# Magnitudes by Abs on ScalarE, both shifts of a pair on VectorE, and the quantised row's transposing transfer issued first

**Profiler page.** How to read it: one execution, slowest core, us unless ns; L and a number is a source line. 1 busy time by engine, 2 the same in 40 slices (tenths; PEclk the granted TensorE clock), 3 DMA queues, 4 the chain that set the end, 5 groups by cost and what they waited for, 6 DMA issues and landing times.

```text
span 197.5 us, 2211 instructions
## 1 busy us (share of the span) xinstructions
PE 133.5 (68%) x695; PEld 72.9 (37%) x703; DVE 155.3 (79%) x264; ACT 72.6 (37%) x97; POOL 135.6 (69%) x165
## 2 busy tenths in 40 slices
PE   0000002535459869895998999999988999999900
PEld 0000002424124354443545545445445455455500
DVE  1599999999966940999969889889889679874551
ACT  2112407886536042464261551641641441240000
POOL 2415694989284968377999989989989844564450
PEclk9999999957555969999999999999999999999975
DMA  6999999998004910223635526536536357625233
GB/s 212 335 395 387 388 387 313 203 207 162 0 0 75 161 33 0 53 63 73 134 106 133 131 93 153 120 88 163 84 107 133 118 121 186 149 63 164 68 145 106
DMA packets 33385, 29.68 MB, mean 150 GB/s; under 512 B 22651, under 2 KB 22907, under 8 KB 33374
## 3 DMA queue, kind: packets, MB, share of 16 engines
q1 hardware_dynamic: 29982, 21.16, 37.1%
q0 software_dynamic: 3392, 8.39, 19.6%
HBM read 19.98 MB, written 4.19 MB: 122 GB/s over the span
## 4 chain that ended last, share of the span: by engine, by line
DVE 41%; POOL 22%; PE 13%; issue 8%; DMA 7%; ACT 7%; SPq 1%; POOLq 0%; DVEq 0%; ACTq 0%
DVE idx L863 5%; DVE sums L853 5%; POOL qx L366 4%; DVE cmax L762 4%; DMA ctx_sb<-in_ctx 4%; DVE magic L616 3%; DVE magic L624 3%; PE scores L912 3%; PE scores L911 3%; PE scores L910 3%; DVE stats L753 3%; POOL qw L366 3%; DVE cmax L677 3%; DVE val L631 3%; POOL x_sb L456 3%
## 5 line engine op out<-in xcount | busy, mean ns | idle before, releaser
L910 PE MATMUL scores<-whi,z2T 128*128 128x512 f16 (+1 forms) x192 | 66.3, 345 | 0.0
L911 PE MATMUL scores<-wlo,z2T 128*128 128x512 f16 (+1 forms) x192 | 66.1, 344 | 0.0
L912 PE MATMUL scores<-whi,z2T 128*128 128x512 f16 (+1 forms) x192 | 66.0, 344 | 0.0
L525 ACT ACTIVATE trans<-x_sb,small 128x512 f32<-128x512 f32 x14 | 10.9, 782 | 61.6 <-POOL small L407 61.6
L449 POOL DMA_INDIRECT z<-in_L_ffn_vector_pool,pool_row x16 | 18.0, 1125 | 14.3 <-DVE pool_row L865 12.3
L910 PEld LDWEIGHTS scores<-whi,z2T 128*128 128x128 f16 x192 | 19.0, 99 | 18.0 <-issue 0.9
L911 PEld LDWEIGHTS scores<-wlo,z2T 128*128 128x128 f16 x192 | 19.0, 99 | 16.9 <-issue 0.3
L912 PEld LDWEIGHTS scores<-whi,z2T 128*128 128x128 f16 x192 | 18.9, 99 | 15.8 <-issue 0.5
L925 PE MATMUL prod<-ident,spread 128*128 128x128 f32 x2 | 0.9, 462 | 33.8 <-DVE spread L689 33.8
L853 DVE CUSTOM_DVE_ANT_0 sums<-scores,gb 128x1251 f32<-128x1251 f32 x15 | 21.8, 1451 | 2.5 <-PE scores L912 2.5
L863 DVE FIND_INDEX8 idx<-top,sums 128x8 uint32<-128x1251 f32 x16 | 23.3, 1455 | 0.0
(11 more groups left out here) (83 smaller groups left out, 209.4 us busy)
## 6 DMA issues: line engine op xcount, KB each, us to landing
ctx_sb<-in_ctx SPq DMA_DIRECT2D x4, 1024.0 KB, 13.2
x_sb<-in_mask_Bx1xS_ff POOLq DMA_DIRECT2D x4, 1024.0 KB, 14.7
out<-x_sb SPq DMA_DIRECT2D x15, 256.0 KB, 2.0
x_sb<-in_x SPq DMA_DIRECT2D x3, 1024.0 KB, 14.0
gate_sb<-in_L_ffn_gate_w SPq DMA_DIRECT2D x1, 1280.0 KB, 15.3
x_sb<-in_x SPq DMA_DIRECT2D x2, 512.0 KB, 3.8
gate_sb<-in_L_ffn_gate_w SPq DMA_DIRECT2D x1, 1024.0 KB, 14.3
gb<-in_L_ffn_gate_b SPq DMA_DIRECT2D x1, 625.5 KB, 13.4
```

The source lines that it names most:

```text
L910: pe.matmul(dst, z2lo[:, par, k, :], whi[:, k, lo:hi], start=k == 0, stop=False)
L911: pe.matmul(dst, z2hi[:, par, k, :], wlo[:, k, lo:hi], start=False, stop=False)
L912: last = pe.matmul(dst, z2hi[:, par, k, :], whi[:, k, lo:hi], start=False, stop=k == KT - 1)
```

**Starting point.**

| what | value |
|---|---|
| time, median of 3 | 199.55 us (198.42 to 199.7) |
| profiled execution: its time, its span | 199.31 us, 197.5 us |
| busy PE / DVE / ACT / POOL | 133.5 / 155.3 / 72.6 / 135.6 us |
| chain that ended last, by engine | DVE 41%, POOL 22%, PE 13%, issue 8%, DMA 7%, ACT 7% |
| granted TensorE clock, mean | 0.92 |

**Reference program.**

```python
def quant(t):                                  # one scale for the whole tensor
    scale = 448.0 / max(max(abs(t)), 1e-12)
    return float8_e4m3(clip(t * scale)) / scale
x = x + einsum('bmk,bkn->bmn', quant(layernorm(x)), quant(ctx)) + mask
h = layernorm(x)
i = argmax(einsum('bsh,vh->bsv', h, gate_w) + gate_b)      # 1251 scores for a row
x = x + where(i == 1250, h, pool[min(i, 1249), 16])
```

**Modification.** ScalarE writes the magnitudes into the magic tile with Abs, ahead of the copy of the values, for all units from the fourth on; VectorE makes the magic number from them in one pass, without the exponent pass, and shifts both tiles of a pair; GpSimd's shift in the main loop is gone; and SyncE issues the quantised row's transposing transfer ahead of the split row's.

```diff
+OFF_EDGE = 1.0 + 1.5 * 2.0 ** -7
...
             def step(n, b, j):                              # SyncE
+                if ahead(n, 5):
+                    transpose_qx(n + 5)
                 if ahead(n, 3):
                     transpose_z2(n + 3)
-                if ahead(n, 5):
-                    transpose_qx(n + 5)
...
                     if h == len(unit) - 1:                  # GpSimd, quantise
                         between()
-                        if step is not None:
-                            pool.wait_ge(shift_pool_done, step + 1)
...
                 pool.wait_ge(magic_done, k + 1)             # GpSimd, shift
+                pool.wait_ge(val_done, k + 1)
...
                     pool.wait_ge(shift_done, n + NFIRST)    # GpSimd, step
-                    if len(unit) == 2:
-                        pool.wait_ge(magic_done, n + NFIRST + 1)
-                        pool.tensor_tensor(val[:, (j + NFIRST) % 2, 1, :], val[:, (j + NFIRST) % 2, 1, :],
-                                           magic[:, (j + NFIRST) % 2, 1, :], ALU.add).then_inc(shift_pool_done, 1)
...
-            def values(unit, slot):                         # ScalarE
+            def values(unit, slot, magnitudes=True):
...
+                    if magnitudes:
+                        act.activation(magic[:, slot, :, :], src[:, t:t + 2, :], ACT.Abs, scale=scale).then_inc(abs_done, 1)
                     last = act.activation(val[:, slot, :, :], src[:, t:t + 2, :], ACT.Copy, scale=scale)
                 else:
+                    if magnitudes:
+                        for h, (kind, t) in enumerate(unit):
+                            src, scale = sources[kind]
+                            last = act.activation(magic[:, slot, h, :], src[:, t, :], ACT.Abs, scale=scale)
+                        last.then_inc(abs_done, 1)
...
-                values(FIRST_UNITS[k], k % 2)
+                values(FIRST_UNITS[k], k % 2, k >= FIRST_ABS)    # FIRST_ABS = 3
...
+            def magics_of_abs(k, slot, tiles=2):            # VectorE
+
+                dve.wait_ge(abs_done, k - FIRST_ABS + 1)
+                dve.tensor_scalar(magic[:, slot, 0:tiles, :], magic[:, slot, 0:tiles, :], E4M3_MIN_NORMAL, MAGIC * OFF_EDGE,
+                                  ALU.max, ALU.mult).then_inc(magic_done, 1)
+
             def first_shifts(k, tiles):
 
-                exponents(k, k % 2)
-                magics(k, k % 2)
+                magics_of_abs(k, k % 2)
+                dve.wait_ge(val_done, k + 1)
                 shifts(k, k % 2, tiles)
...
-            exponents(5, 1)
-            magics(5, 1)
+            magics_of_abs(5, 1)
+            dve.wait_ge(val_done, 6)
...
-            exponents(LAST_FIRST, LAST_FIRST % 2)
-            magics(LAST_FIRST, LAST_FIRST % 2)
+            magics_of_abs(LAST_FIRST, LAST_FIRST % 2)
...
                 if unit:                                    # VectorE, step
-                    exponents(n + NFIRST, slot, len(unit))
-                    magics(n + NFIRST, slot, len(unit))
-                    shifts(n + NFIRST, slot, 1)
+                    magics_of_abs(n + NFIRST, slot, len(unit))
+                    dve.wait_ge(val_done, n + NFIRST + 1)
+                    shifts(n + NFIRST, slot, len(unit))
```

More of the change, by code:

```diff
@@ L168, in build @@
         bias_set = sem("bias_set")
-        shift_pool_done = sem("shift_pool_done")
         w0_shifted = sem("w0_shifted")
@@ L184, in build @@
         val_done = sem("val_done")
+        abs_done = sem("abs_done")
         expo_done = sem("expo_done")
@@ L222, in build @@
         X0_UNIT = 2
+        FIRST_ABS = 3
         LAST_STEP = NT - 7
@@ L352, in gate_rest, with quantise @@
                 pool.tensor_tensor(wlo[:, k, :], gate_scaled[k][:, 0:G], whi[:, k, :], ALU.subtract).then_inc(wlo_pool_done, 1)
-            def quantise(unit, k, slot, x_slot, between=lambda: None, step=None):
+            def quantise(unit, k, slot, x_slot, between=lambda: None):
                 if isinstance(k, int) and k == LAST_FIRST:
@@ L477, in step @@
                             pool.wait_ge(qx_landed[t % TB], qx_landings(t - TB))
-                    quantise(unit, n + NFIRST, (j + NFIRST) % 2, (j + 5 + (n == LAST_STEP)) % 4,
-                             step=n if len(unit) == 2 else None)
+                    quantise(unit, n + NFIRST, (j + NFIRST) % 2, (j + 5 + (n == LAST_STEP)) % 4)
                 if 1 <= n < NT - 1:
```

**After the run.** New time over old: 0.9955, so close to no change.

The changed kernel takes 198.66 us (median of 16 runs, 197.7 to 199.48) against 199.61 us before (16 runs on the same chip): ratio 0.9955, 95% interval 0.9934 to 0.9976, so about 0.95 us faster. The profiled execution took 198.39 us, with a span of 196.6 us and a mean granted clock of 0.93. VectorE is busy for 149.9 us, GpSimd for 129.6, ScalarE for 88.4 and TensorE for 131.7.

A forecast was written before the change was run, and what follows sets the result against it. From 94 us TensorE all but sets the pace, GpSimd and VectorE nearly as full. Gains of 0.6 (long wait) and 1.7 (eight steps) less 0.4 (prologue) give about -1.9 us: 197.6 us, 195.2 to 200.4 at eight in ten.

The forecast's parts named there:

- eight main-loop steps were to give back 1.7 us: Main loop to 156 us: about eight steps each lose 0.25 us of idle TensorE and give back most, some 1.7 us.
- a loss of 0.4 us was forecast: Prologue: last pair's magnitudes, about 1.13 us on ScalarE, delay the z2 copy; only 0.68 returns, a loss of 0.4 us.
- The z2 transfer "just in time": Main loop: the z2 transfer waits until the row is quantised, but TensorE needs it only after the product.
- the feared case: z2 transfer lands after the product in nine steps, 0.4 us each: some 203.5 us; slower by over 1% given 0.15.
- The long wait between 87 and 94 us: TensorE's longest wait for the transposed quantised row: gives back some 0.6 us of its 2.1, z2 transfer landing close behind.

**Why the prediction was half right.**

The prediction said 197.6 us, 1.9 us faster; the kernel became 0.95 us faster (ratio 0.9955, 0.9934 to 0.9976). The direction and the range held. The size did not, and the gain came from another place than was forecast; that the sign came out right is in part luck, as a term that failed was offset by another that failed the other way.

**The main cause.** The change moves the second tile's rounding shift from GpSimd (1.18 us) to VectorE, where one instruction over both tiles now takes 1.23 us and reads two operands from SBUF. GpSimd's operations that fall into it are held: in one step of two the last layer-norm coefficient, a 128x1 operation of 0.26 us, takes 1.33, and in the other the gather's issue takes 1.82 us instead of 1.09. Before the change the coefficient took about 0.6 us in each step and the gather's issue 1.1. ScalarE and then VectorE itself wait for that coefficient, so two steps take 15.47 us where they took 15.10, though GpSimd and VectorE both have less to do. With the shift replaced by a one-operand maximum of the same length (1.22 us; the rounding is left out) the gather's issue takes 1.09 us inside it, the coefficient is done in 0.26 us before it starts, TensorE is busy without a gap (15.10 of 15.10 us), a step takes 7.23 us and the kernel 196.29 us, ratio 0.982 (0.9772 to 0.9869). The Trainium skill, page "SBUF — State Buffer", section "Who interferes with whom", says that a VectorE instruction with two inputs in SBUF contends with a GpSimd instruction that reads SBUF, and that one with a single input outside the two-port modes does not. The traces agree for the gather's issue, which reads its row numbers from SBUF: 1.82 us in the shift, 1.09 in the maximum. For the coefficient they agree on the first half alone, 1.33 us behind the shift, as it never ran beside the maximum.

**The step that failed: eight main-loop steps were to give back 1.7 us.** The sum charged the wider shift with VectorE's extra time alone, 1.23 - 0.69 us, and set against it the exponent pass of 0.68. It took the two engines' times as independent, and did not ask what GpSimd has to do during the shift. In fact TensorE's idle time grew: with no gap TensorE needs 14.47 us for two steps (in the run with the maximum), so it stood idle for about 0.6 us of 15.10 before and for about 1.0 of 15.47 after. Six steps to 148 us lost 1.1 us in the traces; the step behind them gave 1.8 back, for a cause that no run isolates, and part of that was lost again in the last steps, where TensorE sets the pace. Net the term came out near zero: the kernel before with the change in the first seven units alone took 198.55 us, ratio 0.9937 (0.9909 to 0.9965), which is all of the gain. No run made the change in the main loop alone.

**The first units: a loss of 0.4 us was forecast, and the change made there alone gave all of the gain.** ScalarE's extra 1.13 us of magnitudes does stand ahead of the z2 copy that VectorE waits for, but that copy started at 72.08 us for 71.99, hardly later, since the second row's coefficients were ready 0.68 us sooner (69.26 for 69.94 us). With the exponent pass gone VectorE's shift ran earlier and no longer held GpSimd's last coefficient (0.26 us for 1.25). So the 0.68 us of the last exponent pass, which the forecast had counted as a return on a larger loss, came as a gain: GpSimd's next shift started at 73.80 us for 74.45, and the first row maxima 0.66 us sooner. The same holding that costs the main loop its gain was here moved to an earlier operation, where it cost less.

**The z2 transfer "just in time": it was not, and it did not matter.** TensorE's waits for the transposed quantised row fell from 5.1 to 1.6 us, and 2.8 us of waits for the transposed split row (z2T) came instead. That looks like the cause, but with the order of the transfers put back the kernel took 198.56 us (0.9947, 0.9914 to 0.998), with 4.5 us of waits for the one and 0.3 for the other; and the kernel before with the order alone changed took 200.26 us (1.0031, 0.9993 to 1.0069). As VectorE and GpSimd set the pace at which the rows for both transfers are ready, the order only chooses where TensorE's spare time is spent. For the same reason the feared case, 0.4 us lost again in every step, did not come: in the kernel with the order alone z2T did land late, for 2.7 us in six waits, and the step stayed at 7.55 us.

**The long wait between 87 and 94 us**, TensorE's for the quantised row, fell from 2.14 to 1.57 us, as forecast (0.6), but a z2T wait of 0.84 us stood right behind it, so by the two waits together TensorE gained nothing there.

**What to carry to other kernels.**

When work moves between VectorE and GpSimd, a sum of busy times is not enough: list which VectorE instructions read two operands from SBUF, and see which GpSimd operations fall into them. A tiny operation on the critical chain that falls into a long one can cost nearly the whole length of the long one (here 1.07 us of 1.23). And when a wait for one transfer turns into a wait for another of the same size, the order need not be the cause: look for the loop that paces both.

**What the runs showed of the hardware.**

- GpSimd's coefficient of one element per partition took 0.26 us by itself and up to 1.33 us when it started behind VectorE's two-operand shift of 1.23 us. Starting during the exponent pass of the kernel before (0.68 us, one operand of 16-bit integers) it took 0.62, ending 0.13 us behind that pass.
- The issue of the indirect gather on GpSimd was held as well: 1.82 us when it began during the shift, 1.09 during a one-operand maximum of 1.22 us.
- VectorE's multiplication of 128x1024 f32 values by a per-partition scalar took 0.75 us, where the addition of two operands of that size took 1.23. The coefficient, which started 0.03 us behind it, took 0.77 us, and the gather's issue 1.35, so it held GpSimd too, though for a shorter time.
